# A two-layer decoder: loads issued in small parts, tiles unrolled, and another order of the first layer

### What does this kernel compute?

```python
# x: (32,128,128), ctx: (32,128,96)
x = LN(x + L0_attn(x))        # 16 heads of 64, softmax, projection, residual, own layer norm
x = LN(x + cosine(x @ Wv.T + bv, ctx @ Wt.T + bt))     # (128,128) per sequence
x = LN(x + moe(x))            # 8 experts, top 2, at most 256 rows per expert, 128->512->128
x = LN(x + L1_attn(x))        # 16 heads of 64, q and k of unit length, alibi, causal, 2 null keys
x = LN(x + L1_xattn(x, ctx))  # 16 heads of 8 over the context
x = LN(x + moe(x))            # 8 experts, top 2, no capacity
```

### Which lines change?

SyncE issues x and context ahead of the first weights; the loads of the first mixture, the clearing of the row lists and all loads of layer 1 (until now issued by ScalarE at its start) are spread over halves 0 to 21 of the first layer, and the second mixture's over halves 0 to 8 of the second. The loops of SyncE over both layers, and those of VectorE and TensorE over the tiles, are emitted straight; expert numbers are read six at a time, and VectorE puts the bias row ahead of the other pieces of a tile step. The first layer takes another order of pieces on all engines and another assignment of banks.

```diff
-D_LOADS = 27
+D_LOADS = 28
+BATCH = 6
-        A_ORDER = [(7, "tnr", -3), (4, "P10", -2), (3, "P01", -2), (2, "P11", -2), (0, "x1T", -3), (1, "tn", -2),
...
+        A_ORDER = [(0, "vT", -3), (7, "O0", -2), (2, "O1", -2), (1, "D", -3), (0, "qk2", 0), (2, "v0", -1),
+                   (4, "x2T", -4), (6, "tT", -1), (0, "Y", -2), (7, "L", -4), (3, "qk0", 0), (0, "tn", -1),
+                   (4, "cT", 0), (6, "tnr", -2), (5, "P10", -1), (1, "qk1", 0), (3, "P00", -1), (0, "qk3", 0),
+                   (7, "P01", -1), (1, "S00", 0), (6, "S01", 0), (5, "C", -5), (2, "xT", 1), (0, "v1", -1),
+                   (7, "x1T", -2), (4, "S10", 0), (3, "S11", 0), (1, "P11", -1)]
+        class TileExperts:
+            def __init__(self, engine, name):
+                self.engine, self.of = engine, {}
+                self.registers = [[engine.alloc_register(f"{name}{u}{n}") for n in range(BATCH)] for u in range(2)]
+
+            def load(self, first):
+                if 0 <= first < TILES and first % BATCH == 0:
+                    n = min(BATCH, TILES - first)
+                    registers = self.registers[first // BATCH % 2][0:n]
+                    self.engine.load(registers, tile_expert[0:1, first:first + n])
+                    for k in range(n):
+                        self.of[first + k] = self.engine.snap(registers[k], min_val=0, max_val=E - 1)
# SyncE
-            for tile, w in ((a_wq, L0_attn_w_q), (a_wk, L0_attn_w_k), (a_wv, L0_attn_w_v)):
-                sp.dma_start(tile[:], w).then_inc(a_weights, 16)
-            sp.dma_start(a_wp[:], L0_attn_w_proj.rearrange("(c p) n -> p c n", p=128)).then_inc(a_weights, 16)
+            def load_for_later(n):
+                if 0 <= n < 4:
+                    if n == 0:
+                        sp.wait_ge(zeros_set, 1)
+                    clear_rows(n)
+                elif n == 4:
+                    clear_lists()
+                elif 5 <= n < 13:
+                    load_expert(0, n - 5, L0_ffn_W1, L0_ffn_W2)
+                elif n == 13:
+                    sp.dma_start(d_wq[:], L1_attn_Wq).then_inc(d_weights, 16)
...
+                elif 18 <= n < 20:
+                    load_null_rows(n - 18)
...
             def a_half(h):
                 load_x(h(2))
                 load_ctx(h(2))
-                if h.reg is None and h.start == 0:
-                    load_mixture(0, L0_ffn_W1, L0_ffn_W2)
...
-            AQ.run(sp, a_half)
+                if h.start == -2:
+                    for tile, w in ((a_wq, L0_attn_w_q), (a_wk, L0_attn_w_k)):
+                        sp.dma_start(tile[:], w).then_inc(a_weights, 16)
+                elif h.start == -1:
+                    sp.dma_start(a_wv[:], L0_attn_w_v).then_inc(a_weights, 16)
+                    sp.dma_start(a_wp[:], L0_attn_w_proj.rearrange("(c p) n -> p c n", p=128)).then_inc(a_weights, 16)
+                load_for_later(h.start)
+
+            AQ.run_straight(sp, a_half)
...
-                if h.reg is None and h.start == 0:
+                if h.start == 0:
                     read(sp, F0, f"Y{E - 1}", 0)
-                    load_mixture(1, L1_ffn_W1, L1_ffn_W2)
+                if 0 <= h.start < E:
+                    load_expert(1, h.start, L1_ffn_W1, L1_ffn_W2)
+                if h.start == E:
...
-            DQ.run(sp, d_half)
+            DQ.run_straight(sp, d_half)
# ScalarE, at its start
-            act.wait_ge(null_zero, 1)
-            act.dma_start(d_wq[:], L1_attn_Wq).then_inc(d_weights, 16)
-            act.dma_start(d_wkv[:], L1_attn_Wkv).then_inc(d_weights, 16)
...
# TensorE, layer 0 (GpSimd, ScalarE and VectorE are reordered alike)
             def a_half(h):
-                ctx_norm_row(h(-3))
-                a_p_turn(h(-2), 1, 0)
-                a_p_turn(h(-2), 0, 1)
-                a_p_turn(h(-2), 1, 1)
-                x1_turn(h(-3))
...
-                a_scores(h(-1), 0)
-                a_scores(h(-1), 1)
...
+                a_p_turn(h(-1), 1, 0)
+                a_qk(h(0), 1)
+                a_p_turn(h(-1), 0, 0)
+                a_qk(h(0), 3)
+                a_p_turn(h(-1), 0, 1)
+                a_scores(h(0), 0)
                 places(h(-5), AQ, a_chosen, SOFTMAX + CHOOSING)
                 a_x_turn(h(1))
+                a_v(h(-1), 1)
+                x1_turn(h(-2))
+                a_scores(h(0), 1)
+                a_p_turn(h(-1), 1, 1)
# VectorE, tiles
             def tile_step(h):
+                experts.load(h.start + 3)
+                t_bias(h(1), experts.of.get(h.start + 1))
                 t_turned(h(2))
-                t_results(h(-1), experts.get((-1, h.start)))
-                t_bias(h(1), experts.get((1, h.start)))
-                t_w1(h(2), experts.get((2, h.start)))
-
-            F1.run(dve, tile_step, tile_experts)
+                t_results(h(-1), experts.of.get(h.start - 1))
+                t_w1(h(2), experts.of.get(h.start + 2))
+
+            F1.run_straight(dve, tile_step)
# TensorE, tiles
             def tile_step(h):
-                t_down(h(-1), experts.get((-1, h.start)))
+                experts.load(h.start)
+                t_down(h(-1), experts.of.get(h.start - 1))
                 t_turn(h(2))
                 t_up(h(1))
 
-            F1.run(pe, tile_step, tile_experts)
+            F1.run_straight(pe, tile_step)
```

More of the change, by code:

```diff
@@ L498, in group_of, with row, column @@
             return tensor[:, g * GROUP:(g + 1) * GROUP, :]
+        def row(w, n):
+            return w.rearrange("(a n) -> a n", a=1).broadcast_to([128, n])
+        def column(w):
+            return w.rearrange("(n a) -> n a", a=1)
+        class TileExperts:
[9 more added lines that the diff above has]
+                        self.of[first + k] = self.engine.snap(registers[k], min_val=0, max_val=E - 1)
         block = ctx.enter_context(nc.Block())
@@ L505, in _, with load_expert @@
             sp.dma_start(f_b1[:], L0_ffn_b1.rearrange("e (c p) -> (e c) p", p=128)).then_inc(t_biases_loaded, 16)
-            for tile, w in ((a_wq, L0_attn_w_q), (a_wk, L0_attn_w_k), (a_wv, L0_attn_w_v)):
-                sp.dma_start(tile[:], w).then_inc(a_weights, 16)
-            sp.dma_start(a_wp[:], L0_attn_w_proj.rearrange("(c p) n -> p c n", p=128)).then_inc(a_weights, 16)
[L510 to L513, removed]
+            def load_expert(m, e, w1, w2):
+                sp.dma_start(f_w1[:, e, :], w1[e, :, :]).then_inc(f_weights[m], 16)
+                sp.dma_start(f_w2[:, e, :, :], w2[e, :, :].rearrange("(c p) n -> p c n", p=128)).then_inc(f_weights[m], 16)
@@ new lines, in clear_rows, with clear_lists @@
+            def clear_rows(n):
+                middle = rows_in.rearrange("(e r) n -> e r n", e=E)[2 * n:2 * n + 2, B * T - CAPACITY:B * T + CAPACITY, :]
+                sp.dma_start(middle.rearrange("e (p a) n -> p e (a n)", p=128), zeros[:, 0:8 * D].rearrange("p (e n) -> p e n", e=2))\
+                    .then_inc(zeroed, 16)
+            def clear_lists():
+                list_starts = lists[0:E * LIST, :].rearrange("(e r) n -> r e n", e=E)[0:T, :, :]
+                for n, rows in enumerate((list_starts, lists[E * LIST:, :].rearrange("(e r) n -> r e n", e=E))):
+                    sp.dma_start(rows[:, :, 0:D], zeros[:, 0:E * D].rearrange("p (e n) -> p e n", e=E)).then_inc(zeroed, 16)
+                    sp.dma_start(rows[:, :, D:D + 1], spare_row[:, n, :].unsqueeze(2), allow_slow_non_contiguous=True)\
+                        .then_inc(zeroed, 16)
@@ new lines, in load_null_rows @@
+            def load_null_rows(par):
+                sp.dma_start(qk_scale[par * HD:(par + 1) * HD, :], column(L1_attn_q_scale)).then_inc(d_weights, 16)
+                sp.dma_start(k_scale[par * HD:(par + 1) * HD, :], column(L1_attn_k_scale)).then_inc(d_weights, 16)
+                for n in range(NNULL):
+                    for tile, at in ((null_k, 2 * n), (null_v, 2 * n + 1)):
+                        sp.dma_start(tile[2 * par + n::4, par * HD:(par + 1) * HD], L1_attn_null_kv[par::2, at, :]).then_inc(d_weights, 16)
@@ new lines, in load_for_later @@
+            def load_for_later(n):
[9 more added lines that the diff above has]
+                    sp.dma_start(d_wq[:], L1_attn_Wq).then_inc(d_weights, 16)
+                elif 14 <= n < 16:
+                    half = slice((n - 14) * INNER, (n - 13) * INNER)
+                    sp.dma_start(d_wkv[:, half], L1_attn_Wkv[:, half]).then_inc(d_weights, 16)
+                elif n == 16:
+                    sp.dma_start(d_wo[:], L1_attn_Wout.rearrange("(c p) n -> p c n", p=128)).then_inc(d_weights, 16)
+                elif n == 17:
+                    sp.dma_start(d_g[:], column(L1_attn_norm_g)).then_inc(d_weights, 16)
+                    sp.dma_start(d_b[:], column(L1_attn_norm_b)).then_inc(d_weights, 16)
+                    sp.wait_ge(null_zero, 1)
+                elif 18 <= n < 20:
+                    load_null_rows(n - 18)
+                elif n == 20:
```

(174 more changed lines are left out.)

15 lines of the change are left out of this document (1 added, 14 removed), and 4 rows, old and new, of the table A_ORDER.

### Where does the old version spend its time?

The page is one execution under the profiler, slowest core; times in us unless marked ns, Lnnn a source line. Parts: engine busy times, 40 slices in busy tenths (PEclk is TensorE's granted clock), DMA queues, the critical chain, the costliest instruction groups (busy, mean ns, idle before and its releaser), DMA issues.

```text
span 1747.6 us, 48640 instructions
## 1 busy us (share of the span) xinstructions
PE 1501.8 (86%) x13734; PEld 1235.3 (71%) x13735; DVE 1350.8 (77%) x4622; ACT 1298.0 (74%) x5074; POOL 1133.0 (65%) x2127
## 2 busy tenths in 40 slices
PE   2699999999998385999999999999999998488880
PEld 2588888889887273677777777777777777388880
DVE  1388888888887424899999999999999996544444
ACT  1477777777775134899999999999999997244445
POOL 2257677777776315677777877777777764256665
PEclk9899999999999586999999999999999998599995
DMA  3700000000000113000000001010100000012214
GB/s 117 175 10 16 17 15 17 14 17 15 17 15 11 52 34 109 13 12 16 17 18 13 15 16 18 14 14 16 18 13 14 16 9 8 28 50 54 54 50 147
DMA packets 69233, 56.56 MB, mean 32 GB/s; under 512 B 20800, under 2 KB 59904, under 8 KB 68992
## 3 DMA queue, kind: packets, MB, share of 16 engines
q1 hardware_dynamic: 55184, 31.03, 6.8%
q0 software_dynamic: 8448, 17.35, 4.4%
q10 hardware_dynamic: 5488, 6.94, 1.1%
HBM read 33.75 MB, written 19.44 MB: 30 GB/s over the span
## 4 chain that ended last, share of the span: by engine, by line
PE 49%; DVE 21%; issue 10%; POOL 7%; DMA 6%; ACT 4%; SPq 2%; ACTq 1%; DVEq 0%; POOLq 0%
PE bank L1936 10%; PE bank L1967 7%; PE bank L2358 4%; DMA picked<-rows_out,picked_row 4%; PE bank L1997 3%; PE bank L1973 3%; PE bank L2014 3%; PE bank L2157 3%; PE bank L2231 3%; DVE norm L1545 3%; PE bank L2021 3%; DVE neg_top L1603 2%; PE bank L2351 2%; DVE probs L1611 2%; DVE probs L1595 2%
## 5 line engine op out<-in xcount | busy, mean ns | idle before, releaser
L1047 ACT ACTIVATE probs<-probs,neg_top 128x130 f32<-128x130 f32 (+1 forms) x1024 | 397.9, 399 | 14.9 <-DVE neg_top L1603 10.8
L1936 PE MATMUL bank<-ident,probs 128*128 128x128 f32 x1624 | 252.8, 284 | 43.6 <-issue 18.1
L1223 DVE COPY pT<-bank 128x512 f32<-128x512 f32 (+2 forms) x272 | 155.4, 573 | 132.2 <-PE bank L1936 129.9
L1936 PEld LDWEIGHTS bank<-ident,probs 128*128 128x128 f32 x1624 | 192.3, 147 | 74.6 <-issue 35.1
L935 ACT ACTIVATE probs<-bank,neg_top 128x128 f32<-128x128 f32 x512 | 180.7, 381 | 33.5 <-DVE neg_top L1240 33.5
L1047 ACT ACTIVATION_READ_ACCUMULATOR probs<-probs,neg_top 128x1 f32 x1024 | 201.8, 197 | 0.0
L2157 PE MATMUL bank<-d_wkv,xT 128*128 128x512 f32 x256 | 140.2, 631 | 16.9 <-DVE null_sims L1586 15.6
L683 POOL TENSOR_TENSOR probs<-probs,inv_sum 128x512 f32<-128x512 f32 x128 | 132.8, 1038 | 32.1 <-DVE inv_sum L1249 32.1
L1173 ACT ACTIVATE oT<-bank,y 128x128 f32<-128x128 f32 x288 | 82.2, 368 | 91.3 <-DVE y L1857 90.2
L783 POOL TENSOR_TENSOR probs<-probs,inv_sum 128x512 f32<-128x512 f32 x128 | 130.7, 1045 | 26.6 <-DVE inv_sum L1630 25.9
L922 ACT ACTIVATE pT<-bank 128x512 f32<-128x512 f32 x192 | 114.7, 598 | 14.9 <-PE bank L1936 14.7
(11 more groups left out here) (354 smaller groups left out, 4766.1 us busy)
## 6 DMA issues: line engine op xcount, KB each, us to landing
f_w<-in_L_ffn_W SPq DMA_DIRECT2D x32, 256.0 KB, 5.3
probs<-lists SPq DMA_DIRECT2D x72, 64.5 KB, 1.8
f_w<-results_of ACTq DMA_DIRECT2D x8, 512.0 KB, 5.0
ctx_in<-in_ctx SPq DMA_DIRECT2D x64, 48.0 KB, 2.3
xin<-in_x SPq DMA_DIRECT2D x32, 64.0 KB, 1.8
rows_in<-t_b SPq DMA_DIRECT2D x1, 2048.0 KB, 12.6
xin<-X SPq DMA_DIRECT2D x32, 64.0 KB, 1.9
out_x<-X SPq DMA_DIRECT2D x8, 256.0 KB, 2.3
```

The lines of the kernel that those rows point to most:

```text
L1047: done = nc.scalar.activation(probs[:, unit % 2, k, first:], sims[:, unit % 2, k, first:], ACT.Exp, bias=neg_top[:, unit, k:k + 1], accum_ ...
L1223: drained(use, name, nc.vector.tensor_copy(out, src(b)))
L1936: return nc.tensor.transpose(out, src, ident[0:k, 0:k])
```

### What were the times without the change?

| what | value |
|---|---|
| time, median of 3 | 1742.58 us (1741.19 to 1746.97) |
| profiled execution | 1749.42 us, span 1747.6 us |
| mean granted TensorE clock | 0.943 |
| PE busy | 1501.8 us (86%) |
| DVE busy | 1350.8 us (77%) |
| ACT busy | 1298.0 us (74%) |
| POOL busy | 1133.0 us (65%) |
| chain that ended last | PE 49%, DVE 21%, issue 10%, POOL 7%, DMA 6%, ACT 4% |

### What happened to the run time?

Faster: a run takes 2.4% less time than it did.

The changed kernel took 1701.03 us (median of 4 runs, 1700.33 to 1704.7), the kernel before 1743.77 us in the runs beside it (1741.19 to 1746.97). The ratio is 0.9758, with a 95% interval of 0.9736 to 0.9781: 42.7 us less. The two profiled executions lie 47.7 us apart (spans of 1747.6 and 1699.9 us), since the one of before took 1749.42 us, 5.7 us over its median.

What follows compares the result with a forecast made beforehand. TensorE was taken to bound layer 0 once the pipeline runs, with gains at the edges: 12 + 14 + 3 + 18 + 2 = 49 us off 1742.6, rounded down a little for moved stalls, predicting 1697 us, range 1676 to 1722.

Steps and rivals of the forecast that it cites:

- The start: Layer 0's start: moving the second layer's loads from ScalarE to SyncE lets the first work begin sooner, 12 us.
- The burst: Layer 0, 63 to 72 us: sixteen expert loads and the clearing delay x in one queue; one expert per half saves 14 us.
- The steady sequences: Layer 0, some thirty sequences of about 15.8 us: TensorE-bound, new order given nothing of its own, 4 us either way.
- the strongest way to the other side: Layer 0: new bank order brings waits of 2 us or more into each of 30 sequences, ending at 1755 us; slower 0.02.
- The drain: End of layer 0: somewhat shorter with the change, 2 us.
- The second layer: Second layer: its expert loads stretch a picked-row transfer to 6.86 us from 3.5 to 4; spreading them saves 3 us.
- The tiles: Mixture tiles: six numbers read ahead and bias row first free about 0.25 of 0.35 us per tile, 18 us over 72.

### Why was the prediction right in its total and wrong in two of its steps?

The forecast was 1697 us, with a range of 1676 to 1722; measured were 1701.03 us. The sum of forecast terms was 49 us against 42.7 between the medians and 47.7 between the profiled executions.

**The main cause.** Nearly two thirds of the gain were won in the first 90 us, where TensorE had stood still for loads: 30.2 of the 47.7 us lead of the profiled executions exist at the second sequence's projection (88.57 against 58.38 us), and with the loads changed alone the kernel took 1718.03 us, 24 to 26 us less than before. The rest is 14.3 us in the tiles of the last mixture, 171.74 against 157.46 us between the first and the last down matmul.

**The start: right.** The claim was that ScalarE's issuing of the second layer's loads delays everything by 12 us. Before, ScalarE issued them from 9.19 to 26.44 us. The first matmuls of q and k came at 16.90 instead of 29.12 us, 12.2 us sooner, and the first projection 13.5 us sooner. With only these loads given back to ScalarE the changed kernel took 1715.15 us, 14.1 us more, and its first projection went from 43.24 to 59.18 us. The mark of the projection moves by 3 us with the clock alone: two kernels with the same first layer as the changed one began q and k at 16.89 and 16.90 us too, and had the first projection at 46.53 and 46.35. Their granted clock was 0.50 and 0.62 between 32 and 36 us, where it was 1.00 in the changed kernel, though TensorE had been busy 1.48 or 1.49 of the 4 us before in all three.

**The burst: right in its cause and about right in its size, and not the only cure.** The claim was that sixteen expert loads and the clearing in one queue hold back x for 14 us. The second projection followed the first by 15.14 us after, by 31.85 before: 16.7 us. The size is not steady from execution to execution: three other kernels that keep the old loads and the old order had 28.60, 28.93 and 26.42 us there, a stall of 11 to 14 us. This accounts for part of the 5 us by which the profiled gain exceeds that of the medians. SyncE was behind with x by 13.9 us: its slot was free at 58.24 us and the load issued at 72.12, to land at 78.33. The clock is a part of the stall too, which the claim did not price: after the 9 us in which TensorE worked 0.53, the granted clock was 0.50 from 72 to 80 us and 0.87 from 80 to 90, and it is 1.00 there in the changed kernel.

What was long in the burst were the issues of the four clearings of small rows, 2.14 to 4.60 us each and 14.9 us from the first until the next x load, while the sixteen expert loads were issued within 11 us. The clearings were long only there. In the changed kernel, where no expert load goes ahead of them, the same four transfers take 4.6 us to issue (start us, us):

```profile
84.31 0.43 SPq L542 DMA_DIRECT2D lists<-t_b  x1
84.78 0.58 SPq L543 DMA_DIRECT2D lists<-spare_row  x1
85.41 1.35 SPq L542 DMA_DIRECT2D lists<-t_b  x1
86.80 2.19 SPq L543 DMA_DIRECT2D lists<-spare_row  x1
```

So the clearings alone do not account for the burst's length; which of the transfers ahead, the experts or the 2 MB clearing between them and the lists, makes these issues long was not tested.

What the prediction did not see is that the new order removes the same stall by itself. With the order alone the kernel took 1729.11 us and the second projection followed the first by 15.16 us, with the burst untouched. GpSimd's bias additions, which free x's slot and thereby let the in-order SyncE go on towards the burst, went from 43.83 to 28.62 us, and the first expert load from 45.57 to 32.69. The loads alone led by 28.9 us at the thirty-first sequence, the order alone by 17.8, both by 29.8. To give the new order nothing of its own was therefore right only on top of the loads. The Trainium skill, in "DMA: Bandwidth & Descriptors", section "Anatomy of one DMA — SWDGE (gpsimd) path", says that any semaphore wait happens on the issuing sequencer before dispatch. The trace agrees, as with the order alone SyncE issued x at 29.51, context at 32.32 and then the burst from 32.69 us, each wait holding back all that stood behind it.

**The steady sequences: right.** PE was busy 199.92 of 200 us before and 200.00 after; projections 1 to 30 take 456.65 and 457.06 us. The waits of 2 us for each sequence, the strongest way to the other side, did not come.

**The drain: right in sign, under-sized.** 2 us were given to it. It is 4.9 us at the last projection, 17.13 against 12.20 us from the one before. Over all runs it was 12.2 to 13.6 us with the new order and 14.6 to 17.9 with the old. About 1 us of it is lost again by the first tile.

**The second layer: wrong.** The claim was 3 us, because the burst of the second mixture's loads stretches a picked-row transfer to 6.86 us. From the last projection of layer 0 to the first tile's down matmul it took 968.8 us before and 969.7 after. Over the ten profiled executions, with each part of the change made or undone, it lies between 965.4 and 969.8 us, with the old loads and the new. The stretched transfer did go: the longest picked-row transfer is 4.0 to 4.2 us in the three kernels with the new loads whose traces have the landings of all, and 5.6 to 6.9 in the five with the old loads. By the output projections of the second layer the lead is 37.1 us at its first sequence (705.53 against 668.41 us), 39.6 at the seventh and 35.8 at the last; at the first down matmul it is 33.8. Something is thus won in the first sequences and lost again later. The step that failed was to take a transfer shorter at one place for time off the end of the layer. What takes the lead back is not shown.

**The tiles: about right in size, wrong in most of its mechanism.** The claim was 18 us because VectorE's bias row, whose number is read at each pair's head, holds ScalarE and so TensorE, and because reading six ahead and the bias first frees it. The tiles gained 14.3 us. The row's place gained little: with the bias row put back in its old place the changed kernel took 1703.3 us and its tiles 159.86 us, against 157.46. Reading six instead of two gained nothing: by two the kernel took 1697.2 us, with 151.30 us for the tiles, so the six cost 6 us. The step that failed was to take the longest wait of the stretch, ScalarE's 73.7 us for the bias row, as the one that sets the pace, and so to give TensorE's own reads nothing. TensorE's straight form alone gave 7.5 us, VectorE's, with the bias row first, 8.4. With the loops kept but no expert number read on either engine the tiles took 139.14 us, PE idled 0.5 us ahead of its down matmuls, and ScalarE still waited 50.4 us for that row. What the old loops lost, 0.8 us per pair, hangs on the numbers that each engine reads inside a loop. That both kinds of reads cost time, on VectorE as on TensorE, leaves a part of the claim standing; the near agreement of 18 and 14.3 us is in part luck, as the six at a time, which should have gained, cost 6.

The Trainium skill says in "Runtime: NRT & Kernel Launch", section "Instruction fetch mechanics", that a taken branch whose target lies outside the two pages of instructions that are held forces a fetch before execution goes on, one reason why kernels prefer full unrolling. This case shows no price of the branches: with both loops and their branches kept, and operands at fixed addresses, steps of 1.90 and 1.99 us alternate, less than the 2.04 us of the straight form. A straight form without reads was not run, nor is it known whether these targets lay inside the pages. Whether the old loops' price lies in the read or in its address, which the loop must compute, is open. The operands addressed by the number cannot be the most of it: the straight form with reads of two has them too and takes 2.03 or 2.04 us at most tiles, against 2.42 on the mean in the old loops.

### What carries over to other kernels?

Where one engine issues all loads in order, ask what its next wait is and which engine ends it: a burst does no harm when that wait ends early enough, and a reordering that frees the slot sooner can remove the same stall as splitting the burst; the two gains do not add. An engine's start should issue only what its own first work needs; twenty-seven issues cost 12 to 14 us here. A long wait of an engine that is not the bottleneck need be no lever, and a run that takes its supposed cause away shows this. Values read into registers are best read in straight code a few at a time: two at a time was 6 us faster over 72 tiles than six.

### What was not expected of the hardware?

Clearing lists of small rows held SyncE's queue for 2.14, 3.56, 4.60 and 4.43 us, one issue each, right behind a burst of sixteen expert loads, each of 256 KB, that took 0.43 to 1.35 us to issue; with no expert load ahead the same four took 0.43, 0.58, 1.35 and 2.19 us. With six numbers read at a time by TensorE a step of 2.86 to 2.95 us stood at every other read, twelve tiles apart, and one of 2.09 to 2.19 us at the reads between, while reads of two in the same straight form left most steps at 2.04 us. Loops over the same tiles that read nothing ran at 1.96 us for a tile on the mean, with fixed addresses, faster than any straight form tried.
